# Second attention of a four-layer kernel: the state's update moved on TensorE, its decay on VectorE, one low part to GpSimd

## The edit

On TensorE the state's update leaves `rest`. It becomes a function `state`, which is called in `begin` right behind q and k of the next tile, in front of the transposes of the finished tile's output. It is also called in the first `begin`, ahead of the loop. It still waits for the low part of v, both parts of the decayed keys, and the masking of all four groups of scores of its tile. On VectorE the state's multiplication by its decay stands ahead of the wait for the update. The low part of the decayed keys is made on GpSimd, in one instruction behind the low part of the keys, where VectorE used two.

```diff
--- before.py
+++ after.py
@@ -1776,9 +1776,19 @@
                     pe.wait_ge(m["y_out"], n)
                     stage_v(n % TILES)
 
-                    pe.wait_ge(m["kdhi"], n)
-                    pe.wait_ge(m["kdlo"], n)
-                    pe.wait_ge(m["sd_r"], n * HG)
+                    pe.wait_ge(m["kvlo"], n + batch)
+                    for g in range(NG):
+                        for j in range(2):
+                            pe.matmul(op[:, HD + g * 64:HD + (g + 1) * 64], qkt[:, par, 0, g, :],
+                                      kvs[:, par, j, g, :], start=g == 0 and j == 0, stop=False,
+                                      skip_group_check=True)
+                    attend(t, n, par)
+
+                def state(n, par):
+                    pe.wait_ge(m["vlo"], n + 1)
+                    pe.wait_ge(m["kdhi"], n + 1)
+                    pe.wait_ge(m["kdlo"], n + 1)
+                    pe.wait_ge(m["sd_r"], (n + 1) * HG)
                     for g in range(NG):
                         last = three(pe, upd[:, g * HG * DH1:(g + 1) * HG * DH1],
                                      lambda i: kd[:, par, i, g * HG:(g + 1) * HG].rearrange(
@@ -1787,12 +1797,7 @@
                                      g == 0, g == NG - 1)
                     last.then_inc(m["upd_full"], 1)
 
-                    pe.wait_ge(m["kvlo"], n + batch)
-                    for g in range(NG):
-                        for j in range(2):
-                            pe.matmul(op[:, HD + g * 64:HD + (g + 1) * 64], qkt[:, par, 0, g, :],
-                                      kvs[:, par, j, g, :], start=g == 0 and j == 0, stop=False,
-                                      skip_group_check=True)
+                def attend(t, n, par):
                     for i in range(HG):
                         pe.wait_ge(m["sdhi"], t * HG + i + 1)
                         if i < HG - 1:
@@ -1827,6 +1832,7 @@
                                 last.then_inc(m["sc_full"], 1)
                     pe.wait_ge(m["ra_r"], n * 3 + 3)
                     stage_qk((n + 1) % TILES)
+                    state(n, par)
                     if t is None:
                         return
 
@@ -1908,6 +1914,9 @@
                     pool.wait_ge(m["qklo"], n + 1)
                     pool.tensor_tensor(kx[:, :, 0, :], ra[:, H1:2 * H1, :], qks[:, H1:2 * H1, 0, :],
                                        ALU.subtract).then_inc(m["kxr"], 1)
+                    pool.wait_ge(m["kdhi"], n + 1)
+                    pool.tensor_tensor(kd[:, par, 1], bcast(kd32[:].unsqueeze(2), P, H1, 2, DH1), kd[:, par, 0],
+                                       ALU.subtract).then_inc(m["kdlo"], 1)
 
                 def rest(batch, t, par):
                     a(t + 1, 0, 0, 1 - par)
@@ -1950,10 +1959,6 @@
                                            ALU.mult, ALU.subtract).then_inc(m["vlo"], 1)
                     v.wait_ge(m["qkhi"], n + 1)
                     v.tensor_tensor(qks[:, :, 1, :], ra[:], qks[:, :, 0, :], ALU.subtract).then_inc(m["qklo"], 1)
-                    v.wait_ge(m["kdhi"], n + 1)
-                    for rep in range(2):
-                        ins = v.tensor_tensor(kd[:, par, 1, :, rep], kd32[:], kd[:, par, 0, :, rep], ALU.subtract)
-                    ins.then_inc(m["kdlo"], 1)
 
                 def a3(n, par):
                     v.wait_ge(m["tx_full"], n + 1)
@@ -1974,11 +1979,11 @@
                 def rest(batch, t, par):
                     n = t + 1
 
+                    v.tensor_tensor(kv[:], kv[:], bcast(rc[:].unsqueeze(2), P, NG, HG * DH1),
+                                    ALU.mult).then_inc(m["dvo"], 1)
                     v.wait_ge(m["upd_full"], n)
                     v.tensor_tensor(kvu[:], upd[:, 0:HD].rearrange("p (g e) -> p g e", g=NG),
                                     bcast(kvmask[:].unsqueeze(1), P, NG, HG * DH1), ALU.mult).then_inc(m["dvo"], 1)
-                    v.tensor_tensor(kv[:], kv[:], bcast(rc[:].unsqueeze(2), P, NG, HG * DH1),
-                                    ALU.mult).then_inc(m["dvo"], 1)
                     v.wait_ge(m["dvo"], t * 4 + 2)
                     v.tensor_tensor(kv[:], kv[:], kvu[:], ALU.add).then_inc(m["kv_r"], 1)
                     a2(n, 1 - par)
```

## What the kernel has to compute

```python
def step(kv, qkv):
    qi, ki, vi = qkv
    inter = jnp.einsum('bhcd,bhde->bhce', qi * q_decay[None, :, :, None], kv)
    scores = jnp.einsum('bhcd,bhsd->bhcs', qi, ki) * dmask[None]
    intra = jnp.einsum('bhcs,bhse->bhce', scores, vi)
    kv_new = r_C[None, :, None, None] * kv + jnp.einsum('bhcd,bhce->bhde', ki * k_decay[None, :, :, None], vi)
    return (kv_new, inter + intra)
...
q, k = rotary(x @ Wq), rotary(x @ Wk)
y = rms_norm(lightning_attn(q, k, x @ Wv), rms_w) @ Wo
```

## Where the time went without the edit

| | before |
|---|---|
| time, median of 3 runs | 1652.96 us (1651.46 to 1656.44) |
| the profiled execution: its own time | 1654.73 us |
| its span in the trace | 1653.0 us |
| TensorE matmuls busy | 1251.9 us, 76% of the span |
| VectorE busy | 958.9 us, 58% |
| ScalarE busy | 816.5 us, 49% |
| GpSimd busy | 630.5 us, 38% |
| mean granted TensorE clock | 0.859 |

### Its profile

One profiled execution on the slowest core, in us unless ns is written; L12 is line 12 of the kernel. 1 busy time (PEld: TensorE's weight loads), 2 busy tenths in 40 slices (PEclk: granted clock), 3 DMA queues, 4 the chain that ended last, 5 costly groups with the idle time before them and its releaser, 6 DMA issues. The chain is left out here.

```text
span 1653.0 us, 35686 instructions
## 1 busy us (share of the span) xinstructions
PE 1251.9 (76%) x13401; PEld 901.9 (55%) x13401; DVE 958.9 (58%) x2422; ACT 816.5 (49%) x1631; POOL 630.5 (38%) x546
## 2 busy tenths in 40 slices
PE   1699999999999999999851587995046667634992
PEld 1467677777677677677640365874024444412561
DVE  4566556565556665656627463442757777774336
ACT  6665555555555555555513452432355555535331
POOL 2443344443444532233313372324334444445301
PEclk9999999999999999999985698998556655655996
DMA  5311012210000000000004172223100000000001
GB/s 173 107 66 58 20 66 69 69 65 18 9 11 14 14 5 5 5 2 5 5 28 139 45 230 65 79 77 126 61 1 1 0 0 0 0 23 19 20 0 51
DMA packets 38534, 72.35 MB, mean 44 GB/s; under 512 B 7549, under 2 KB 30719, under 8 KB 37504
## 3 DMA queue, kind: packets, MB, share of 16 engines
q1 hardware_dynamic: 34992, 62.05, 11.9%
q0 software_dynamic: 3408, 8.46, 1.4%
HBM read 57.84 MB, written 31.80 MB: 54 GB/s over the span
## 5 line engine op out<-in xcount | busy, mean ns | idle before, releaser
L1504 ACT ACTIVATE a_ms<-a_mem 128x516 f32<-128x516 f32 x112 | 67.4, 601 | 271.6 <-PE a_mem L1392 271.6
L1240 PE MATMUL a_pj<-xt,a_w 128*128 128x512 f16 x768 | 191.1, 386 | 12.7 <-DVE a_w L1543 8.5
L1619 DVE RECIPROCAL a_rdk<-a_numk 128x2 f32<-128x2 f32 x112 | 19.0, 170 | 189.8 <-PE a_numk L1377 189.2
L1240 PEld LDWEIGHTS a_pj<-xt,a_w 128*128 128x128 f16 x768 | 65.8, 99 | 95.8 <-issue 23.9
L1210 POOL TENSOR_TENSOR a_sm<-a_sm,a_red 128x512 f32<-128x512 f32 x32 | 33.4, 1043 | 208.4 <-DVE a_red L1574 208.4
L1555 DVE SCALAR_TENSOR_TENSOR a_sg<-a_x,a_ee 128x512 f32<-128x512 f32 x128 | 100.4, 784 | 7.3 <-ACT a_ee L1470 6.8
L1205 POOL TENSOR_TENSOR a_vs<-a_v,a_vs 128x512 f16<-128x512 f32 x64 | 73.7, 1162 | 74.5 <-ACT a_v L1476 74.4
L1918 POOL TENSOR_TENSOR a_sds<-a_sd,a_sds 128x512 f16<-128x512 f32 x51 | 66.2, 1324 | 89.2 <-ACT a_sds L1890 89.2
L306 PE MATMUL n_pt<-ident,n_hi 128*128 128x128 f16 x96 | 12.4, 310 | 114.7 <-ACT n_hi L250 114.7
L1277 PE MATMUL a_pj<-a_w,xt 128*64 128x256 f16 x1536 | 95.7, 274 | 0.9 <-ACT a_x L1468 0.9
L1225 POOL TENSOR_TENSOR a_at<-a_at,a_am 128x512 f32<-128x512 f32 x64 | 81.5, 1274 | 37.6 <-DVE a_at L1593 29.0
(11 more groups left out here) (269 smaller groups left out, 3424.0 us busy)
## 6 DMA issues: line engine op xcount, KB each, us to landing
x_by_expert<-blank SPq DMA_DIRECT2D x8, 2210.0 KB, 9.6
f_wst<-w_ffn SPq DMA_DIRECT2D x18, 341.0 KB, 4.2
f_wst<-w_ffn SPq DMA_DIRECT2D x15, 384.0 KB, 3.6
f_xg<-x_by_expert SPq DMA_DIRECT2D x39, 130.0 KB, 2.1
a_wst<-w_attn SPq DMA_DIRECT2D x24, 192.0 KB, 2.4
x_first<-x_turned SPq DMA_DIRECT2D x4, 512.0 KB, 5.6
a_at<-wo_attn SPq DMA_DIRECT2D x1, 2048.0 KB, 14.3
y_attn<-a_yst SPq DMA_DIRECT2D x128, 16.0 KB, 1.5
```

Source lines behind the costliest of these rows:

```text
L1240: last = pe.matmul(out, wa(i), xa(j), start=start and n == 0, stop=stop and n == 2, skip_group_check=True)
L1504: act.activation(ms[:, :, :, 0:DH + 1], mem[:, :, :, 0:DH + 1], ACT.Copy).then_inc(m["ms_r"], 1)
```

## A guess before measuring

The prediction took the second attention's tile-to-tile dependence loop as the bound, with no engine full. Gains of 0.4 us (slow) and 0.75 us (fast) over 16 tiles gave 9 us, 7 after end costs: 1646 us, 1640 to 1653.

## Measured

Change in run time: -0.72%.

| | before | changed |
|---|---|---|
| time, median of 4 runs each | 1653.61 us (1651.46 to 1656.44) | 1642.36 us (1638.89 to 1644.04) |
| ratio | | 0.9928, 95% interval 0.9904 to 0.9952 |
| the profiled execution, its span | 1653.0 us | 1642.1 us |
| first masking of the scores to the last (16 tiles) | 1229.14 to 1460.06: 230.9 us | 1231.38 to 1449.25: 217.9 us |
| last masking to the end of the span | 192.9 us | 192.8 us |

The kernel became 11.2 us faster, 0.7%. In the two traces the second attention became 13.0 us shorter. It began 2.2 us later in the changed kernel's trace, behind layers that the change does not touch. In the traces of the six kernels with unaltered layers ahead of it, it begins between 1224.55 and 1231.38 us, so the total of a single trace says less than the length of the second attention. What follows it takes the same time.

What follows compares the result with a forecast made beforehand.

Steps and rivals of the forecast that it cites:

- The update and its chain gone from behind v: Second attention, v to transposes of q and k: taking TensorE's update and VectorE's chain away gives about 1.15 us per tile.
- The square's wait: Square before the norm, waiting for VectorE: following the copy at once saves 0.25 us (slow tile) or 0.65 us (fast).
- The update in front of the transposes of the output: TensorE: update (0.84 us) waits for all four maskings, then transposes (estimated 0.65 us); projection and v come 1.0 us later.
- Half of the tiles: Second attention's 16 tiles: half slow (transposes 1.01 us) gaining 0.4 us, half fast (0.61 us) gaining 0.75 us; 9 us.
- The last tile's delay and the additional update: Ends of the second attention: last tile keeps the 1.0 us delay, one more update at the start; 7 us remain.
- The rival: GpSimd's new low part late or holding up other work: update and projection slip 0.8 us per tile, about 1659; slower 0.10.

## Afterwards

### Why the prediction was right, and where its terms were off

In this part a tile runs from the masking of its scores to the masking of the next tile's, and it is called slow where TensorE's matmuls of the output projection took 1.46 us together and fast where they took 0.83 us.

The forecast was 1646 us, within 1640 to 1653; measured were 1642.36 us, 11.2 us less than before. The main cause is the one that it named: the loop from tile to tile became shorter between v and the transposes of the next q and k, by 1.16 us, and between those transposes and the square of the norm, by 0.35 us. TensorE's update and VectorE's work on it no longer stand between v and the low part of q and k, and the low part of the decayed keys no longer stands on VectorE in front of the output that is squared. Of these 1.51 us the later update gives back 0.28 us in tiles with a fast output projection and 0.77 us in tiles with a slow one. That is 1.23 us for a fast tile (14.49 to 13.26) and 0.73 us for a slow one (15.00 to 14.27), and 13.0 us for the 16 tiles in the traces. With the update behind the transposes of the output, where it gives nothing back, the kernel took 1634.49 us.

Step by step:

- *The update and its chain gone from behind v are worth 1.15 us.* Right: 1.16 us in fast and in slow tiles.
- *The square's wait is worth 0.25 us in a tile whose transposes of q and k take 1.01 us, and 0.65 us where they take 0.61 us.* The mechanism was right, the sizes were not: it was 0.35 us in all tiles. Without the wait the square even starts 0.09 us before the copy in front of it ends, so the gain is 0.10 us more than the idle time. The 0.65 us belonged to tiles whose transposes ran in 0.61 us, and the changed kernel has none of those; its transposes took 1.01 us in every tile. With the keys' part moved alone, 12 of the last 15 tiles had fast transposes, and a tile there took 13.61 us against 14.37, 0.76 us less.
- *The update in front of the transposes of the output delays the projection by 1.0 us.* This is the term that was most mis-sized: 0.28 us in fast tiles, 0.77 us in slow tiles. The sum took 0.84 us for the update and an estimated 0.65 us for the transposes, one behind the other. In 9 of the last 15 tiles they took 0.52 and 0.39 us, at the higher clock, and the transposes began 0.36 us (slow: 0.63 us) behind the update's start, before it was over. That the delay was on the path was right: with the update called behind these transposes the kernel took 1634.49 us, 7.9 us less, and the copy for the projection went back to 3.05 us behind the masking.
- *Half of the tiles have transposes of 1.01 us and gain 0.4 us, half have transposes of 0.61 us and gain 0.75 us.* (The terms of the latter, 0.15 and 0.65 us, make 0.80.) Of the last 15 tiles 4 had transposes of 0.61 us before, and none afterwards. What divides the changed kernel's tiles is the speed of the projection: 4 of 15 were slow before and 6 afterwards. At the earlier mix the change would have brought two tiles times about 1.1 us, some 2 us, more.
- *The last tile's delay and the additional update cost 2 us.* At the end nothing of it showed: behind the last masking the projection came 0.29 us later, but to the end both traces have the same time (192.9 and 192.8 us). The additional update stands in the first tile. There v came 3.41 us behind the first masking instead of 2.48, and the tile still became 0.42 us shorter (13.50 to 13.08), less than the 0.73 to 1.23 us of the others; how much of that the additional update makes is not shown.
- *The rival, that GpSimd's new work comes late and holds up the update.* It did not come. The low part took 1.15 us on GpSimd (1322.22 to 1323.37), and the next update started at 1328.50, right behind the masking.

A tile whose transposes take 1.01 us was to gain 0.4 us; it gained 1.23 us with a fast projection and 0.73 us with a slow one. The delay, taken 0.72 and 0.23 us too long, and the square's wait, taken 0.10 us too short, make all of the difference but 0.01 us. The delay alone made the forecast 9 x 0.72 + 6 x 0.23 = 7.9 us too cautious over the last 15 tiles. That the total was off by only 4 us is in part luck: against this error stood the tiles with a wait of 0.65 us, which did not come back, and two more tiles with a slow projection. In the traces the second attention gained 13.0 us where the sum had 7; the medians of the whole kernel gained 11.2 us.

What the sum did not say is that the parts do not add. The keys' low part alone brought 1642.36 us, the keys with the decay 1643.44 us, the move on TensorE alone 1641.71 us, and all together 1642.36 us, against 1653.6 and 1653.8 us before. So the smallest part alone reached the total of the whole change. There are two reasons. First, the decay and the move shorten the same wait: with the update left behind v the decay took the transposes from 10.21 to 9.88 us behind the masking, and with the update moved it took nothing, for in fast tiles the transposes then start 8.69 to 8.88 us behind the masking without it and 8.70 to 8.88 us with it. Second, the mix of clocks differs from kernel to kernel: 3, 10, 2 and 6 slow tiles of 15 in the one trace of each, in that order, and a slow tile costs about 1.1 us more than a fast one in the changed kernel, where it cost 0.5 us more before (15.00 and 14.49). At one clock the order is plain: a slow tile with slow transposes took 15.00 us before, 14.66 with the keys, 14.32 with keys and decay, 14.68 with the move, 14.27 with all.

With four of the six matmuls for q and k left out, all of the last 15 tiles were slow in both kernels, and the change was still worth 0.72 us a tile (15.05 to 14.33 us) and 9.4 us in all (1658.68 to 1649.26 us). So the change gains at an equal clock too. What decides which tile of a run gets the slow projection stays open. It was not the amount of work in the sense of the theory that was tried, that denser tiles are slowed: with less work all of these tiles became slow.

### What to carry to other kernels

Where one tile's result starts the next, follow the loop with the same point of two tiles in a row and price each part of a change as a shift of that point; parts that shorten the same wait do not add. An operation that is moved off one wait has to be put into another engine's wait: with the update in front of the transposes of the output the kernel took 1642.36 us, behind them 1634.49 us. When TensorE changes its clock from tile to tile, compare tiles of equal matmul times before a part of a change is given a price.

### What was not expected of the hardware

Taking matmuls away made the kernel slower. Without four of the six for q and k, the granted clock between 1250 and 1430 us fell from 0.63 to 0.56, and in the changed kernel from 0.58 to 0.50, and the time rose from 1653.4 to 1658.7 us and from 1642.4 to 1649.3 us. In the changed kernel TensorE then idled 2.82 us in front of the update instead of 1.12, and the update took 0.82 us in every one of the last 15 tiles, where 9 of them had 0.52 us. The Trainium skill, "TensorE: Matmul & The Clock Gate", Part 1, says that "the default state is throttled, and activity releases the throttle"; these two runs agree, each against the same kernel with all its matmuls. It does not account for the two full kernels: the changed one puts the same matmuls and one update more into a shorter time, and its granted clock was the lower one, 0.58 against 0.63.

VectorE's decay of the state took 1.38 us in the changed kernel where it had taken 0.415 us (medians of 16), now that it ran while GpSimd made the scores' low parts. It cost nothing: in the changed kernel's tile that starts at 1312.71 us VectorE still idled 0.43 us behind it and the addition that follows, until ScalarE had made the high part of v. The Trainium skill, "SBUF — State Buffer", section "Who interferes with whom", says that a VectorE instruction with two inputs in SBUF contends with a GpSimd instruction that reads SBUF. The trace agrees: this is such an instruction, and it took 0.97 us more. In this trace the delay fell on either engine. In the same tile VectorE's low part of the last scores, which also reads two inputs in SBUF, began at the same 1316.36 us as GpSimd's third low part: it took 0.69 us, while GpSimd's took 1.70 us, where the two ahead of it took 1.16 us each.
